# A selective scan and a quantized matmul: another kernel, with channel-major x and diagonal matrices on TensorE

### Which function is being tuned?

```python
# x: (4, 2048, 4096), 16 states per channel
A = -jnp.exp(A_log)
xp = jnp.einsum('bld,rd->blr', x, x_proj_w)          # 128 + 16 + 16 columns
dt_in, B, C = xp[..., :128], xp[..., 128:144], xp[..., 144:]
dt = softplus(jnp.einsum('blr,dr->bld', dt_in, dt_proj_w) + dt_proj_b)
dA = jnp.exp(dt[..., None] * A)
dBx = dt[..., None] * B[:, :, None, :] * x[..., None]
h = dA_t * h + dBx_t                                  # over time
y_t = einsum('bdn,bn->bd', h, C_t);  y = y + D * x
x = layernorm(x + y)
# w_q = round(W / w_scale), x_q = round(x / a_scale), scales = row maxima / 127
out = layernorm(x + float16((x_q @ w_q.T) * a_scale * w_scale))
```

### What was edited?

The whole kernel is another one. The host hands over x also channel by channel (xT, with the first half in reversed time) and the weights in the layout of their use. A front loop casts x to bf16 and computes x_proj, with B and C by rows of time. Diagonal matrices of B and C per time tile and state are built once. The main loop takes one step per (block, state), with a prefix part running 22 steps ahead: TensorE forms the exponents of the prefix as (running sum) x (diagonal of A), ScalarE takes the exponential, GpSimd multiplies by u (VectorE for every fourth), and TensorE reduces over time with B as weights. For the own half TensorE forms u * B in PSUM as (transposed u) x (diagonal of B), VectorE scans it in two halves of 512, a transposing DMA turns the state, and TensorE multiplies by the diagonal of C and adds up in PSUM. The last part quantizes and transposes W (by DMA) on the way to the matmul, in a listed order of work items.

```diff
+        def on_dve(g):
+            return g % 4 == 1
...
+        def steps():
+            for s in range(-N - LEAD, NS + YLAG + 2):
+                yield s, s + N + LEAD
...
+        @blk.sync
+            for i in range(nD):
...
+                sy.dma_start(out=xraw[i % 4][:], in_=xT[i]).then_inc(xr_ld[i % 4], 16)
...
+                t = s - 1
+                if 0 <= t < NS:
+                    sy.wait_ge(s_done, k_of(t, 1) + 1)
+                    if t >= 4:
+                        sy.wait_ge(y_step, t - 3)
+                    sy.dma_start_transpose(
+                        out=bass.AP(ht[t % 4], 0, [[1024, 128], [128, 8], [1, 128]]),
+                        in_=hb[t % 4][:]).then_inc(ht_ld[t % 4], 16)
...
+        @blk.gpsimd
+                if not on_dve(g):
...
+                    g_.wait_ge(z_done, z_of_e(g) + 1)
+                    if g >= 3:
+                        g_.wait_ge(hp_done, g - 2)
+                    g_.tensor_tensor(gb[g % 3], eb[g % 3], utp[q % 2] ..., OP.mult).then_inc(g_done, 1)
...
+        @blk.scalar
+            for s, g in steps():
+                if 0 <= s < NS:
...
+                    sc.activation(ab[s % 5][:], dto[i % 3][:], AF.Exp,
+                                  scale=A_sb[:, s:s + 1]).then_inc(a_full, 1)
...
+                if g < NS:
+                    sc.wait_ge(z_full, z_of_e(g) + 1)
...
+                    sc.activation(eb[g % 3][:], pz, AF.Exp).then_inc(z_done, 1)
...
+        @blk.vector
+            for n in range(N):
+                for tt in range(nTT):
+                    i = v.tensor_scalar(dB[:, (tt * N + n) * 128:(tt * N + n + 1) * 128], ident[:],
+                                        bcf[:, tt * 32 + n:tt * 32 + n + 1], None, OP.mult)
...
+            def scan(t, h):
...
+                o_b = O_B + (k % 3) * 512
+                v.tensor_tensor_scan(hb[t % 4][:, h * 512:(h + 1) * 512], ab[t % 5][:, h * 512:(h + 1) * 512],
+                                     ps[:, o_b:o_b + 512], first, OP.mult, OP.add).then_inc(s_done, 1)
+            for s, g in steps():
+                if 0 <= s < NS:
+                    scan(s, 0)
+                if 1 <= s <= NS:
+                    scan(s - 1, 1)
...
+        @blk.tensor
+            for s, g in steps():
...
+                    fill_b(t, 0)          # 4 matmuls of 128 columns: uto x dB
...
+                    t_.wait_ge(z_done, z_of_e(g))
+                    for c in range(2):
+                        m = t_.matmul(pz[:, c * 512:(c + 1) * 512], sx[q % 2][:, tt * 128:(tt + 1) * 128],
+                                      dA[q % 2][:, half * 1024 + c * 512:half * 1024 + (c + 1) * 512],
+                                      start=True, stop=True)
+                    m.then_inc(z_full, 1)
...
+                if 0 <= s < NS:
+                    fill_b(s, 1)
...
+                    for c in range(2):
+                        j = 2 * half + c
+                        m = t_.matmul(ps[32 * j:32 * j + 32, O_H:O_H + 512], bct[:, tt * 32:tt * 32 + 32],
+                                      gb[gh % 3][:, c * 512:(c + 1) * 512], start=(tt == 0), stop=(tt == 7), ...)
+                    m.then_inc(hp_done, 1)
...
+                    t_.wait_ge(ht_ld[t % 4], 16 * (t // 4 + 1))
+                    for tt in range(nTT):
+                        m = t_.matmul(py[:, tt * 128:(tt + 1) * 128],
+                                      dC[:, (tt * N + n) * 128:(tt * N + n + 1) * 128],
+                                      ht[t % 4][:, tt * 128:(tt + 1) * 128], start=False, stop=(n == N - 1), ...)
+                    m.then_inc(y_step, 1)
```

More of the change, by code:

```diff
@@ L13 @@
 AX = mybir.AxisListType
+MAGIC = 1536.0
+LEAD = 6
+HPLAG = 3
+YLAG = 3
+U0, U1 = 4, 9
 def _build(D, P, L, N, R):
[L17 to L18 removed]
+    assert R == 128 and N == 16 and P == 1024 and L == 1024 and D % 512 == 0
     T = P + L
     nD = D // 128
[L21 removed]
     nTT = L // 128
[L23 removed]
     XP = R + 2 * N
[L25 to L29, removed]
@@ L62, in _build @@
[L62 to L145, removed]
@@ new lines, in _, with turn @@
+            sy.wait_ge(y_ev, nD)
+            sy.dma_start(
+                out=bass.AP(y_hbm.tensor, (nD - 1) * 128, [[D, 128], [128 * D, nTT], [1, 128]]),
+                in_=bass.AP(ysb[(nD - 1) % 2], 0, [[1024, 128], [128, nTT], [1, 128]]),
+            ).then_inc(y_st[(nD - 1) % 2], 16)
+            def turn(o):
+                sy.wait_ge(q_done, qidx[o] + 1)
+                if o[0] == "L":
+                    sy.dma_start_transpose(
+                        out=bass.AP(xqT, o[1] * D, [[nTT * D, 128], [128, nD], [1, 128]]),
+                        in_=qb[kidx[o] % 2][:]).then_inc(xq_t[o[1]], 16)
+                else:
+                    jg = o[1] // 4
+                    if jg >= 2:
+                        sy.wait_ge(mm_done, max(fidx[(jg - 2, tt)] for tt in range(nTT)) + 1)
+                    sy.dma_start_transpose(
+                        out=bass.AP(wT[jg % 2], (o[1] % 4) * 128, [[nD * 512, 128], [512, nD], [1, 128]]),
+                        in_=qb[kidx[o] % 2][:]).then_inc(w_t[o[1] % 4], 16)
@@ new lines, in _ @@
+            for o in order:
+                if o[0] == "F" and o[1] < nJG - 1:
+                    f = fidx[(o[1], o[2])]
+                    sy.wait_ge(ev_done, f + 1)
+                    sy.dma_start(out=f_hbm[o[2], :, o[1] * 512:(o[1] + 1) * 512],
+                                 in_=fo[f % 4][:]).then_inc(fo_st[f % 4], 16)
+                if o[0] == "w":
+                    turn(("W", o[1]))
+                if o[0] == "m":
+                    turn(("L", o[1]))
+                if o[0] == "l":
+                    k = kidx[("L", o[1])]
+                    sy.wait_ge(act1, k + 1)
+                    sy.dma_start(out=xm_hbm[o[1]], in_=raw[k % 3][:]).then_inc(xm_st[o[1]], 16)
+                if o[0] == "n":
+                    k = kidx[("N", o[1])]
+                    sy.wait_ge(act1, k + 1)
+                    sy.dma_start(out=out_hbm[o[1] * 128:(o[1] + 1) * 128, :], in_=raw[k % 3][:]).then_inc(
+                        out_st[k % 3], 16)
@@ new lines, in _, with load_x, make_u, diag_d @@
+            for i in range(3):
+                n_out = sum(1 for tt in range(nTT) if kidx[("N", tt)] % 3 == i)
+                sy.wait_ge(out_st[i], 16 * n_out)
+        @blk.gpsimd
+        def _(g_):
+            g_.dma_start(out=xpw[:], in_=xpw_in).then_inc(c_xpw, 16)
+            g_.dma_start(out=dtw[:], in_=dtw_in).then_inc(c_dtw, 16)
+            def load_x(i):
+                if i >= 2:
+                    g_.wait_ge(u_done, 2 * (i - 2) + 1)
+                g_.dma_start(out=xp[i % 2][:], in_=xT[i, :, 0:1024]).then_inc(xp_ld[i % 2], 16)
+                if i >= 3:
+                    g_.wait_ge(u_done, 2 * (i - 3) + 2)
+                    g_.wait_ge(y_step, N * (i - 3) + 1)
+                g_.dma_start(out=xo[i % 3][:], in_=xT[i, :, 1024:2048]).then_inc(xo_ld[i % 3], 16)
+            def make_u(i, h):
+                g_.wait_ge(dt_done, 2 * i + h + 1)
+                if h == 0:
+                    g_.wait_ge(xp_ld[i % 2], 16 * (i // 2 + 1))
+                    if i >= 1:
+                        g_.wait_ge(utp_ld[(i - 1) % 2], 16 * ((i - 1) // 2 + 1))
+                    g_.tensor_tensor(uu[0][:], dtp[:], xp[i % 2][:], OP.mult).then_inc(u_done, 1)
+                else:
+                    g_.wait_ge(xo_ld[i % 3], 16 * (i // 3 + 1))
+                    if i >= 1:
+                        g_.wait_ge(uto_ld[(i - 1) % 3], 16 * ((i - 1) // 3 + 1))
+                    g_.tensor_tensor(uu[1][:], dto[i % 3][:], xo[i % 3][:], OP.mult).then_inc(u_done, 1)
+            def diag_d(i):
+                if i >= 3:
+                    g_.wait_ge(y_step, N * (i - 3) + 1)
+                g_.tensor_scalar(dD[i % 3][:], identf[:], vec[:, nD + i:nD + i + 1], None, OP.mult).then_inc(dd_done, 1)
+            def diag_a(i, p):
+                if i >= 2 and p == 0:
+                    g_.wait_ge(z_full, z_of_e(N * (i - 2) + N - 1) + 1)
+                g_.tensor_tensor(
+                    bass.AP(dA[i % 2], p * 512, [[2048, 128], [128, 4], [1, 128]]),
+                    bass.AP(identf, 0, [[128, 128], [0, 4], [1, 128]]),
+                    bass.AP(A_sb, i * N + p * 4, [[NS, 128], [1, 4], [0, 128]]),
+                    OP.mult).then_inc(dd_done, 1)
+            load_x(0)
+            load_x(1)
+            g_.wait_ge(c_id, 16)
+            g_.wait_ge(c_vec, 16)
+            diag_d(0)
+            g_.wait_ge(k_A, 1)
+            for p in range(4):
+                diag_a(0, p)
+            make_u(0, 0)
+            make_u(0, 1)
+            for s, g in steps():
+                if g >= NS:
+                    break
+                q, u = divmod(g, N)
+                if not on_dve(g):
+                    if u in (0, 2):
+                        g_.wait_ge(utp_ld[q % 2], 16 * (q // 2 + 1))
+                    g_.wait_ge(z_done, z_of_e(g) + 1)
+                    if g >= 3:
```

(174 more changed lines are left out.)

1314 lines of the change are left out of this document (436 added, 878 removed).

### Where does the old version spend its time?

One profiled execution on the slowest core, in us unless ns is written; L12 is line 12 of the kernel. 1 busy time (PEld: TensorE's weight loads), 2 busy tenths in 40 slices (PEclk: granted clock), 3 DMA queues, 4 the chain that ended last, 5 costly groups with the idle time before them and its releaser, 6 DMA issues.

```text
span 7582.4 us, 27156 instructions; the slowest of 8 cores (7513.1 to 7582.4 us)
## 1 busy us (share of the span) xinstructions
PE 1461.9 (19%) x5664; PEld 545.3 (7%) x5664; DVE 3693.3 (49%) x4200; ACT 1520.4 (20%) x1258; POOL 0.2 (0%) x4
## 2 busy tenths in 40 slices
PE   1010000100005210000002222222222225601651
PEld 0000000000001000000000000000000012201220
DVE  1222222222220117999968888888888740034002
ACT  0000000000000334555532222222222210011001
POOL 0000000000000000000000000000000000000000
PEclk9999999999997555555555555555555557755775
DMA  2455545555456441000030000000000133243233
GB/s 55 66 67 73 67 76 67 72 70 65 75 66 170 153 164 46 17 17 20 17 51 17 17 17 17 17 17 17 17 17 13 50 105 95 80 130 104 87 100 114
DMA packets 450787, 474.66 MB, mean 63 GB/s; under 512 B 263936, under 2 KB 349952, under 8 KB 446240
## 3 DMA queue, kind: packets, MB, share of 16 engines
q1 hardware_dynamic: 450624, 472.93, 28.7%
HBM read 330.10 MB, written 142.75 MB: 62 GB/s over the span
## 4 chain that ended last, share of the span: by engine, by line
issue 26%; DMA 22%; DVE 20%; PE 12%; SPq 10%; ACT 8%; DVEq 1%; ACTq 0%
PE ps_big L917 6%; SPq L221 5%; ACT slab L653 3%; DMA slab<-wq_st 3%; DVE slab L675 3%; DMA fd<-x_all 3%; DMA fc<-W 2%; DMA fa<-x_all 2%; SPq L292 2%; DMA gd_st<-slab 2%; DVE st L231 2%; DMA slab<-gd_st 2%; DMA f16a<-f_st 2%; PE ps_tr L272 2%; DMA slab<-xT_st 2%
## 5 line engine op out<-in xcount | busy, mean ns | idle before, releaser
L683 DVE TENSOR_TENSOR_SCAN slab<-slab,carry 128x1024 bf16<-128x1024 bf16 x512 | 1174.3, 2335 | 0.0
L653 ACT ACTIVATE slab<-slab,A_sb 128x1024 bf16<-128x1024 bf16 x512 | 556.4, 1139 | 1550.7 <-DMA slab<-gd_st 1218.2
L729 PE MATMUL py<-slab,ident_sb 128*128 128x512 bf16 x1024 | 497.6, 614 | 1283.0 <-DVE slab L692 1283.0
L590 ACT ACTIVATE slab<-fc,bias,A_sb 128x1024 bf16<-128x1024 f32 x512 | 583.0, 1227 | 438.0 <-DVE bias L564 438.0
L621 DVE SCALAR_TENSOR_TENSOR slab<-slab 128x1024 bf16<-128x1024 bf16 x512 | 604.9, 1218 | 6.7 <-ACT slab L590 6.7
L917 PE MATMUL ps_big<-slab 128*128 128x512 bf16 x2048 | 478.9, 399 | 326.1 <-DMA slab<-wq_st 326.1
L675 DVE TENSOR_TENSOR slab<-slab 128x1024 bf16<-128x1024 bf16 x512 | 339.8, 684 | 271.9 <-DMA slab<-gd_st 271.9
L932 DVE TENSOR_TENSOR fc<-ps_big,wsrep 128x512 f32<-128x512 f32 x64 | 39.7, 684 | 769.0 <-PE ps_big L917 769.0
L272 PE MATMUL ps_tr<-ident_sb,slab 128*128 128x128 bf16 x1024 | 129.3, 305 | 1349.5 <-DVE slab L264 1257.9
L692 DVE TENSOR_TENSOR slab<-slab 128x1024 bf16<-128x1024 bf16 x512 | 335.1, 675 | 0.0
L613 DVE TENSOR_TENSOR slab<-slab 128x1024 bf16<-128x1024 bf16 x512 | 329.6, 684 | 0.6 <-DVE bias L564 0.4
(11 more groups left out here) (89 smaller groups left out, 1503.4 us busy)
## 6 DMA issues: line engine op xcount, KB each, us to landing
slab<-wq_st SPq DMA_DIRECT2D x64, 1024.0 KB, 10.8
slab<-xT_st SPq DMA_DIRECT2D x96, 512.0 KB, 3.6
fb<-W SPq DMA_DIRECT2D x128, 256.0 KB, 7.4
wq_st<-slab SPq DMA_DIRECT2D x32, 1024.0 KB, 16.1
fc<-W SPq DMA_DIRECT2D x128, 256.0 KB, 19.1
fa<-x_all SPq DMA_DIRECT2D x32, 512.0 KB, 21.2
xT_st<-slab SPq DMA_DIRECT2D x16, 1024.0 KB, 7.9
fd<-x_all SPq DMA_DIRECT2D x32, 512.0 KB, 22.8
```

The source lines that it names most:

```text
L590: sfin(s.activation(slab[:, qb + k * P : qb + (k + 1) * P], fc[:, 0:P], AF.Exp, scale=A_sb[:, dt * N + n : dt * N + n + 1], bias=bias16[:, ...
L653: sfin(s.activation(slab[:, qb + k * P : qb + (k + 1) * P], slab[:, o_dt_ : o_dt_ + P], AF.Exp, scale=A_sb[:, dt * N + n : dt * N + n + 1]))
L683: return nc.vector.tensor_tensor_scan(slab[:, ph_ : ph_ + P], slab[:, qb + k * P : qb + (k + 1) * P], slab[:, pb_ : pb_ + P], carry[:, dt ...
L729: i = t.matmul(py0[:, qq * QL : (qq + 1) * QL], ident[:], slab[:, pg + qq * QL : pg + (qq + 1) * QL], start=False, stop=(n == N - 1))
```

### How long did it take before?

| | |
|---|---|
| median of 3 runs | 7592.17 us (7589.25 to 7595.93) |
| the profiled execution: span of its slowest core | 7582.4 us (its cores: 7513.1 to 7582.4 us) |
| the profiled execution: mean granted TensorE clock | 0.685 to 0.691 of full speed on all cores |
| VectorE (DVE) busy | 3693.3 us (49%) |
| ScalarE (ACT) busy | 1520.4 us (20%) |
| TensorE (PE) busy | 1461.9 us (19%) |
| GpSimd (POOL) busy | 0.2 us |
| DMA | 474.66 MB, mean 63 GB/s |
| product of 128 x 1024 on VectorE (L675) | 684 ns each |
| running sum of 128 x 1024 on VectorE (L560) | 2283 ns each |
| store of 1 MB in 256-byte pieces (wq_st) | 16.1 us from issue to landing |

### Did it help?

The kernel now needs 58.9% less time.

The kernel takes 3125.45 us (median of 4 runs, 3119.32 to 3130.63) against 7594.05 us of the kernel before on the same chip: ratio 0.4115, 95% interval 0.4108 to 0.4122. The profiled execution has a span of 3129.1 us.

The account below looks back on a forecast made before the run. VectorE was taken to bound the middle before, with stages taking turns outside it; afterwards VectorE's step plus hand-overs sets the loop. Preparing 220 + loop 1630 + end 750 = 2600 us, range 2300 to 3200.

Parts of the forecast that it names:

- preparing: Front: 33.5 MB moved in 105 us at 320 GB/s; with casts, products and the diagonals of B, 220 us.
- the loop: Scan: 534 steps of 3.05 us, VectorE's 2.65 us plus 0.4 us for hand-overs, 1630 us.
- the end: Final product: about 200 MB in 620 us, VectorE about 475 us, 2048 matmuls 479 us; taken as 750 us.
- the waits outside the scan: Preparing (2280 us) and final product (1682 us): loads, engines and stores take turns; the change overlaps these.
- seven passes over 1024 elements: Scan: VectorE's work per (channel block, state) before, which the change takes to one scan.
- 0.4 us of hand-overs per step: Scan loop: flat sum added to VectorE's 2.65 us, making a step of 3.05 us.
- The quarter product: Scan loop, VectorE: a quarter of a product per step, 0.17 us at 0.68 us a product.
- GpSimd, which had no price: Scan loop: no price in the trace; three quarters of a product per step should stay near the other engines.
- the 320 GB/s: Front and end: transfer rate scaled from 97 GB/s at a DMA share of 0.30.
- The forecast's 475 us of VectorE: End: 32 maxima of 4.42 us and as much again in roundings, additions and statistics.
- TensorE at its low clock: Scan loop: 4096 columns at 0.487 us per 512 make 3.9 us a step, total 3050 us; no separate chance.
- the transposing transfers would hold their queue for 13 us each: Scan loop: one 256 KB transfer per step, 534 steps 6940 us, total 7900 us; slower, chance 0.02.

### Why was the prediction right, and where its sum was off?

Forecast were 2600 us in a range of 2300 to 3200; measured are 3125.45 us, near the top of it. By parts, preparing was forecast at 220 us and took 151, the loop at 1630 and took 2125, the end at 750 and took 853: 69 us too much against 495 and 103 too little.

**The main cause, the waits outside the scan.** The forecast said that nearly half of the time before (2280 + 1682 of 7582 us by its windows, in fact a little more than half) lay in stages in which no engine was half busy and steps took turns, and that the change would overlap them. That is what happened: preparing went from 2885 to 151 us and the end from 1579 to 853 us, 3460 of the 4453 us between the two profiled spans. Before, a tile of W went load, maximum, scaling, casts, transposes, store, next load. With 30 of W's 32 tiles left out of the front (their stores kept) the kernel before took 6310.49 us instead of 7554.49, 41.5 us a tile, some 1330 us for all. After, the same W work lies in the end beside the matmuls, three row buffers deep, and that part is still 726 us shorter than without it. In preparing x is no longer transposed, since the host hands it over by channels; the front loop runs at 252 GB/s with a DMA share of 0.86. So a run shows 1330 of the 3460 us; the rest (x's own chain, dt and u in the front, and the end) is read from the windows before and after and was not tried alone.

**The scan gains by VectorE's work, as forecast.** VectorE was busy for 2785 of 3118 us in this part, and is busy for 1495 of 2125 us. The forecast counted seven passes over 1024 elements for each channel block and state; there were five, 5.44 us in all (2784.51 / 512). With four products put back on VectorE in every step, at 0.825 us each, and nothing else changed, the loop took 3232 us, 1107 us more, which is more than the whole gain of 993 us.

**The mis-sized term: 0.4 us of hand-overs per step.** The forecast took a step of 3.05 us, 2.65 of VectorE's work and 0.4 of waiting, 1630 us for 534 steps. The loop took 2125 us, 3.98 us a step: 2.80 us of VectorE's work (1495.12 / 534) and 1.18 us of waiting. The forecast had compared the engines' sums per step, all under 3 us, and put a flat sum on top; it had not followed the order in which each engine meets its waits. A circle from decay exponential to scan to TensorE's matmuls to the prefix exponential and back, 6.72 us for two steps in one turn of the trace, was one hold. With the decay exponential issued one step earlier the kernel took 3011.43 us, and the scan's wait for it fell from 354.0 to 23.1 us. The other hold is the transposing transfer of the state, which lands late once in a channel block, behind the transposition of the next block's u. Without it the kernel took 3073.28 us; with both gone, 2821.34 us. The two thus explain 304 of the 495 us by which the loop missed. (Without the transfers y comes from states that are not transposed: these two times measure the hold and are not those of a kernel that could be used.)

**What is left of the 495 us was not tried**, but two places show in the traces. The first scan starts 99 us after the first prefix step, where 22 steps of 3.05 us make 67: VectorE builds the diagonals of B and C until 194.5 us, and ScalarE waits there once for 34.3 us for VectorE's first product. The forecast had put the diagonals of B into the 220 us of preparing, one reason why that part came out shorter. And once in a channel block, where the prefix's sum becomes the next block's state through two copies of VectorE with matmuls between them, VectorE waits for 7.4 us in the mean, 238 of the 576 us that the scans of the kernel after wait.

**VectorE's work was a little more than forecast**, 2.80 instead of 2.65 us. Two scans of 512 took 1274 + 1254 ns and not the 2335 ns of one of 1024. The quarter product took 832 ns instead of 684, and the running sum 3202 ns in the mean instead of 2283: both read two operands from SBUF while GpSimd works. In the trace of after the running sum took between 2275 and 3941 ns. The Trainium skill, SBUF — State Buffer, section "SBUF: two separate sides", says that a VectorE instruction with two SBUF inputs and a GpSimd instruction that reads SBUF exclude each other for their whole length; these numbers agree, and so do the scans, which read one operand from PSUM and stay within 1246 to 1283 ns.

**GpSimd, which had no price**, was taken to stay near the others, and did: 2287 ns a product, 806 of 1400 us busy. With all products on GpSimd the kernel took 3121.7 us, no different.

**The end was forecast at 750 us and took 853.** Its 200 MB were right (853 us at 235 GB/s), the 320 GB/s were not: scaling a low share of before to a full one gave a rate that the transposing and the plain transfers together did not reach; at a share of 0.85 it was 235 GB/s. Nor did transfers alone bound it: from 2290 to 2700 us the DMA share was 0.91 and TensorE was busy for 136 of the 410 us, but from 2700 to 3010 us TensorE was busy for 296 of 310 us. The forecast's 475 us of VectorE came close (452.09 us measured), but by luck: what it named for them, 32 maxima of 4.42 us and as much again, makes 283.

**The two ways out did not come.** One was that TensorE at its low clock would set the step, at 3.9 us by its columns. The step of 3.98 us is near that by chance: TensorE's work was 2.58 us a step (1378.49 / 534), it was busy for 65% of the loop, and its granted clock was 0.82 of full speed in the mean. The low level (0.50, that is 1.2 GHz) still takes part in the circle: from 1220.8 to 1222.6 us it was granted, and the two matmuls of the exponents took 1.20 us there, against 0.70 us at 1217.01 us; before it fell, from 1216.4 to 1220.7 us, 0.99 was granted and TensorE was busy for 2.23 of the 4.30 us. What the clock adds to the loop was not tried. The other was that the transposing transfers would hold their queue for 13 us each: 1.23 us of the queue and 3.1 us to landing were usual.

### What carries over to other kernels?

Before an engine's work is shortened, look for stages in which no engine is half busy: there one thing waits for another, and here the parts in which they came to overlap gave 3460 of 4453 us. When a loop is sized by the largest sum of work per engine, follow also the circles of waits through the engines' orders, divide the length of each by the steps that it spans, and take the largest; an instruction that is issued one step earlier in its engine's order can make a circle span one step more, so that each step pays less of it. Follow also what happens only once in a block: a flat sum per step hides it. And when removing one hold gives less than it should, look at which wait grew in its place: two holds that cover each other show their worth only when both are gone.

### What did the runs show of the hardware that was not expected?

A GpSimd product and a VectorE product of 128x1024 bf16 stretch each other: with more VectorE products in the loop the mean of GpSimd's went from 2287 to 3421 ns, and those of VectorE took 825 instead of 684 ns. A matmul with fp32r operands and 512 columns took 386 ns at the least, hardly more than the bf16 one (375 ns at the least), but its weight load 192 ns (median) against 98 ns. And TensorE's granted clock was 0.91 of full speed in the preparing part before, where the engine was busy for 388 of 2885 us, but 0.50, the low level, in the scan before, where it was busy for 530 of 3118 us; what made the difference is open.
